# Attention scores in one kernel: the negative maxima of ten more blocks in 26 are written by VectorE instead of multiplied in by TensorE

**Trace summary.** The page is one execution under the profiler, slowest core; times in us unless marked ns, Lnnn a source line. Parts: engine busy times, 40 slices in busy tenths (PEclk is TensorE's granted clock), DMA queues, the critical chain, the costliest instruction groups (busy, mean ns, idle before and its releaser), DMA issues.

```text
span 961.9 us, 31452 instructions
## 1 busy us (share of the span) xinstructions
PE 900.8 (94%) x14355; PEld 535.6 (56%) x14386; DVE 612.5 (64%) x661; ACT 730.5 (76%) x862; POOL 824.4 (86%) x474
## 2 busy tenths in 40 slices
PE   4997899999999999999999999999999999999884
PEld 3322465566656565656566666656566656665551
DVE  5657666766676666666676666676676666673404
ACT  5667787878787877878787878787787877787753
POOL 6546798999889998999899988999899989999980
PEclk9669999999999999999999999999999999999998
DMA  7000000000000000000000000000000000000000
GB/s 200 1 1 1 1 3 2 2 2 3 2 2 2 2 3 2 2 3 2 3 2 2 2 2 3 2 2 2 2 2 3 2 3 2 24 3 2 2 2 22
DMA packets 7436, 7.86 MB, mean 8 GB/s; under 512 B 1352, under 2 KB 6600, under 8 KB 7304
## 3 DMA queue, kind: packets, MB, share of 16 engines
q1 hardware_dynamic: 7160, 5.07, 2.0%
q10 hardware_dynamic: 144, 0.79, 0.3%
HBM read 5.33 MB, written 0.52 MB: 6 GB/s over the span
## 4 chain that ended last, share of the span: by engine, by line
PE 77%; DVE 9%; POOL 7%; ACT 5%; issue 1%; DMA 1%; ACTq 0%; DVEq 0%
PE sc L558 23%; PE acc L595 11%; PE mx L456 10%; PE acc L597 9%; PE acc L600 9%; POOL prob_lo L381 7%; DVE part_max L1005 5%; PE sc L581 4%; PE bank L440 2%; ACT sc L836 1%; PE sc L522 1%; PE bank L444 1%; PE bank L442 1%; PE sc L524 1%; PE sc L523 1%
## 5 line engine op out<-in xcount | busy, mean ns | idle before, releaser
L381 POOL TENSOR_TENSOR prob_lo<-prob 128x1024 bf16<-128x1024 f32 (+1 forms) x416 | 762.8, 1862 | 62.3 <-ACT prob L817 59.1
L1005 DVE TENSOR_REDUCE part_max<-mx 128x1 f32<-128x1024 f32 x384 | 469.6, 1223 | 238.0 <-PE mx L456 237.5
L817 ACT ACTIVATE prob<-sc 128x1024 f32<-128x1024 f32 (+1 forms) x416 | 397.7, 1006 | 132.3 <-PE sc L581 132.2
L595 PE MATMUL acc<-V,prob 128*128 128x65 bf16 x3264 | 306.6, 194 | 8.7 <-POOL prob_lo L381 6.3
L597 PE MATMUL acc<-V,prob 128*128 128x64 bf16 x3264 | 304.7, 195 | 0.0
L595 PEld LDWEIGHTS acc<-V,prob 128*128 128x128 bf16 x3264 | 228.4, 99 | 64.1 <-issue 38.6
L558 PE MATMUL sc<-q_hi,K 64*128 64x512 bf16 x1632 | 248.6, 377 | 8.2 <-ACT sc L836 8.2
L597 PEld LDWEIGHTS acc<-V,prob 128*128 128x128 bf16 x3264 | 232.5, 97 | 0.0
L600 PE MATMUL acc<-V,prob_lo 128*128 128x65 bf16 x3264 | 231.7, 194 | 0.0
L836 ACT CAST sc<-shift 128x1024 f32<-128x1024 bf16 (+1 forms) x207 | 203.6, 984 | 6.6
L456 PE MATMUL mx<-K,q_hi 64*128 64x512 bf16 (+1 forms) x896 | 163.9, 363 | 11.6 <-DVE part_max L1005 8.1
(11 more groups left out here) (169 smaller groups left out, 490.1 us busy)
## 6 DMA issues: line engine op xcount, KB each, us to landing
V<-in_ctx_dram SPq DMA_DIRECT2D x1, 864.0 KB
V<-in_ctx_dram ACTq DMA_DIRECT2D x1, 768.0 KB, 5.0
V<-in_ctx_dram SPq DMA_DIRECT2D x1, 768.0 KB, 7.7
V<-in_x_dram SPq DMA_DIRECT2D x2, 256.0 KB, 6.2
V<-in_L_xattn_Wo_dram SPq DMA_DIRECT2D x2, 256.0 KB, 10.9
ctx_lo<-in_x_dram SPq DMA_DIRECT2D x1, 512.0 KB, 5.4
V<-in_L_xattn_Wq_dram SPq DMA_DIRECT2D x1, 256.0 KB, 6.2
out_dram<-xnT_lo SPq DMA_DIRECT2D x1, 256.0 KB, 2.3
```

What stands on the lines that cost most here:

```text
L381: pool.tensor_tensor(prob_lo[:, s, :], prob[:, s, :], prob_hi[:, s, :], ALU.subtract).then_inc(lo_pool, 1)
L595: pe.matmul(acc4[:, qt, :], hi, V[:, off:off + DH + 1], start=t == 0 and qt == 0, stop=False, skip_group_check=True)
L817: act.activation(prob[:, slots(step), :], sc[step % 2][:, 0:len(tiles_of(step)), :], ACT.Exp, scale=SCALE).then_inc(p_ready, 1)
L1005: dve.tensor_reduce(part_max[:, qts[0], piece:piece + 1], mx[:, :, :], AX.XY, ALU.max).then_inc(mx_taken, 1)
```

**Old kernel.**

- Median of the timed runs: 958.78 us
- Profiled execution: 963.71 us, span 961.9 us
- Mean granted clock of TensorE: 0.976
- TensorE matmul busy: 900.8 us (94%)
- GpSimd busy: 824.4 us (86%)
- ScalarE busy: 730.5 us (76%)
- VectorE busy: 612.5 us (64%)
- Chain that ended last: PE 77%, DVE 9%, POOL 7%, ACT 5%

**Reference program.**

```python
q = (x @ Wq).reshape(B, Nq, H, D)            # x: layer norm of 1024 x 128, 8 heads of 64
k = (context @ Wk).reshape(B, Nkv, H, D)     # context: 6404 x 96
v = (context @ Wv).reshape(B, Nkv, H, D)
sim = jnp.einsum('bihd,bjhd->bhij', q, k) * SCALE
attn = jax.nn.softmax(sim, axis=-1)
out = jnp.einsum('bhij,bjhd->bihd', attn, v).reshape(B, Nq, H * D)
return out @ Wo + bo                         # then a residual, a layer norm and a small gated network
```

**Modification.** In ten of each 26 blocks (two groups) the even step is seeded as well, now by VectorE: it copies `shift` into `sc[0]` behind the second maximum of the block before, and the block's two products by `ones` fall away. `SEED_BLOCKS` holds the blocks for the first and the second half of the queries, which makes 80 blocks of 208. The extra work that a block carries is set by its number: head transposes in block 2, the output product in 3, the Q part in 5, K parts in 7, 9 and 11 of the first half and in 1, 4, 6 and 8 of the second.

```diff
+SEED_BLOCKS = [[1, 3, 6, 8, 10, 12], [1, 9, 11, 12]]
...
 def is_seeded(step):
 
-    return step > 1 and step % 2 == 1
+    g, s = step // STEPS, step % STEPS
+    return step > 1 and (s % 2 == 1 or s // 2 in SEED_BLOCKS[g % HALVES])
+
+
+EVEN_SEEDS = [step for step in range(0, N_STEPS, 2) if is_seeded(step)]
...
                 if is_seeded(step):
-                    pe.wait_ge(seeded, step // 2)
+                    if step % 2 == 1:
+                        pe.wait_ge(seeded, step // 2)
+                    else:
+                        pe.wait_ge(seeded_even, EVEN_SEEDS.index(step) + 1)
...
                     m = pe.matmul(sc[step % 2][:, a, :], ones[half_rows(a), :], shift[half_rows(a), g % 2, :],
-                                  start=False, stop=step != 1, skip_group_check=True)
+                                  start=False, stop=False, skip_group_check=True)
...
+            def seed(step):
+
+                g = step // STEPS
+                if step == 2:
+                    dve.wait_ge(rows_kept, 1)
+                elif step % STEPS == 2:
+                    dve.wait_ge(bank_free, USE["ROWS", g] + 1)
+                dve.wait_ge(p_ready, step - 1)
+                dve.tensor_copy(sc[0][:, :, :],
+                                shift[:, g % 2:g % 2 + 1, :].broadcast_to([P, 2, QG])).then_inc(seeded_even, 1)
+
...
                 if not final:
                     reduce_max(g + 1, 2 * b + 1)
+                if b + 1 in SEED_BLOCKS[half]:
+                    seed(2 * block_n + 2)
```

More of the change, by code:

```diff
@@ L254, in build @@
         seeded = sem("seeded")
+        seeded_even = sem("seeded_even")
         mx_taken = sem("mx_taken")
```

**Outcome.** The kernel now needs 1.8% more time.

The changed kernel takes 973.68 us (median of 11 runs, 972.29 to 985.03) against 955.67 us (median of 10) in the same measurement: 18.0 us more, a ratio of 1.0185 with a 95% interval of 1.0133 to 1.0238. Both kernels' executions fall into two clusters some 10 us apart, with mean granted clocks of 0.969 to 0.976 in the longer ones and 0.985 to 0.993 in the shorter ones, and the profiled execution of before (963.71 us) is of the upper cluster and that of after (974.34 us) of the lower, so that their spans differ by only 10.6 us, and medians or periods inside the loop are compared here instead.

A forecast was written before the change was run, and what follows sets the result against it. The prediction took TensorE to bound the steady loop, about 3.64 us a block. It summed +1.3 us per 26 blocks, seven times +9, plus 1 to 2 for the last two groups: 958.8 + 10.5 is 969 us, range 957 to 977.

The forecast's parts named there:

- The write costs about 1.1 us net: VectorE's added 128x1024 write behind a block's second maximum: 1.1 us net of overlap, from a 1.16 us f32 pass.
- The rival that a bf16 source would make it 0.7 us: VectorE's write takes 0.7 us, fits almost everywhere, group starts lose nothing: about 950 us; no chance of its own given.
- The start of a group loses 0.55 us: At group starts, 0.49 us is free and the write lengthens VectorE's chain by about 0.55 us, twice in 26 blocks.
- A block behind a bare block loses about 0.45 us: After bare blocks, room 0.68 us: write about 0.44 us late, products restart slower; each of two blocks loses about 0.45.
- Behind the head transposes: In the block after the head transposes, with room of 0.94 us, the loss is about 0.2 us.
- behind the short K part: In the block after the short K part, the change breaks even.
- Where the write fits, behind a full Q or K part: After full K or Q parts, room 1.45 us: the write fits and 0.22 us is gained, four blocks of 26.
- The sum: All gains and losses over 26 blocks of the loop: +1.3 us, seven times +9 us.
- The last head and the first group: Last two groups have little Q or K work and GpSimd sets much of their end: 1 to 2 us added.

**Why the prediction had the direction right and the loss too small.**

The changed kernel is 18.0 us slower (955.67 to 973.68 us, ratio 1.0185). A group is one head with half of the queries, 13 blocks. The main cause is the length of the write that VectorE now makes in order behind its second maximum of a block: 1.218 us for 128x1024. Half of the 80 writes stand where VectorE has not that much room before TensorE or VectorE's own next maximum needs it. With only those 40 writes (group starts, after the head transposes, after bare blocks, which carry no extra work) the kernel took 972.14 us at its lowest against 953.03; with only the other 40, behind Q or K parts, it was level with the kernel before (ratio 1.0008); with all 80 writes in place but narrowed to 128x128, 0.284 us each, it took 952.31 us against 954.73.

Point by point:

- **The write costs about 1.1 us net.** Right: it runs 1.218 us, and the instruction behind it starts 0.09 us before its end. I had taken the price from a pass of 1024 f32 elements at 1.16 us. The rival that a bf16 source would make it 0.7 us and the kernel faster did not come about. The Trainium skill, "VectorE: DVE Perf Modes", section "Why PSUM operands drop a tier", says that any PSUM operand caps VectorE at twice its base rate, and fp32 at the base rate itself. The trace agrees: the writes of 128 and of 1024 elements into f32 banks are 934 ns apart, 1.04 ns an element, while a bf16 to bf16 copy of 96x1024 out of PSUM in the prologue took 0.68 us in all.
- **The start of a group loses 0.55 us.** Right, though the terms written down (1.1 less 0.49 us free) make 0.61: the period from block 0 to block 1 rose by 0.55 us in the first half of the queries and by 0.61 in the second (by 0.55 there too, against the kernel with writes only behind Q and K parts). Reduction, write, reduction and division now follow each other on VectorE, where TensorE's maximum products used to fit between the two reductions.
- **A block behind a bare block loses about 0.45 us.** Right in the sum, in part by luck: the terms (0.44 late, 0.17 for the restart, less 0.22) make 0.39, and the two places rose by 0.36 and 0.61 us, 1.0 together for 0.9 forecast. One idle time, 0.68 us, was taken for both, and before the second it was 0.58. Behind the head transposes it was 0.11 + 0.15 us for 0.2 (0.11 by the same terms), and behind the short K part +0.06 for 0.
- **Where the write fits, behind a full Q or K part, the block gains the 0.22 us that TensorE no longer spends.** Wrong, and this is the step that failed. Three of the four blocks gained 0.01 us. TensorE's two groups of maximum products (`mx`) in a block share one pair of banks, so the second must wait until VectorE has reduced the first: 0.43 us from the start of the first to the start of its reduction (448.11 to 448.54), 1.23 us of reduction and 0.05 to the second make 1.71 us. Before, TensorE's own work let the second start 1.74 us after the first (447.74 to 449.48), and without the shift products it would be 1.52. So the round trip let the second start 0.03 us earlier and not 0.22. In the block whose reductions are short (0.71 us) the 0.22 us did come. With reductions of half the columns, 0.69 us, the two starts were 1.52 us apart (437.19 to 438.71), and the same blocks went from 3.63 to 3.42 us a block. I had read the gapless chain of before as "TensorE binds", and overlooked that a second path was only 0.03 us shorter.
- **The sum.** Forecast +1.3 us per 26 blocks; measured +2.2, of which 0.6 is the gain that didn't come and the rest, 0.3, the small excesses above. Seven times that is 15.4 us for 9.
- **The last head and the first group.** I added 1 to 2 us for the last two groups. The first of them, with no Q or K work, lost 2.6 us over its 12 periods, 1.75 of it already with only the writes that elsewhere stand behind Q and K parts, which this group doesn't have. In the first group I had seen nothing special, and it took 3.1 us more than in the run with writes only behind Q and K parts (54.5 and 51.4 us), of which the usual start and block 3 explain 0.8. The 15.4, these 2.6 and the 2.3 left of the 3.1 make 20.3 us, against 18.0 by the medians and 19.0 between the lowest runs (953.26 and 972.29); the difference stays open.

So 969 us was forecast and 973.68 measured, inside the range of 957 to 977: right in the mechanism of the loss, wrong in that half of the writes would pay something back. The time came out nearer than the working deserves. The forecast added 10.5 us to 958.8, the median of two runs 11 us apart; the kernel before took 955.67 in the final measurement, and the loss was 18.0.

**What to carry to other kernels.**

Before work is taken off the engine that a chain shows as gapless, measure the next shorter path between the same two points; here a buffer round trip (product, reduction, product into the same banks) was within 0.03 us of it and kept the gain, and with the writes nearly free GpSimd's own rate, 3.73 us a block, came onto the chain where blocks take 3.63. When work moves to an engine that runs in order, look at the idle time before its next instruction at each place: 1.22 us fit into 1.45 us and cost nothing, and cost 0.4 to 0.6 us where 0.49 to 0.68 was free. A share of 64% busy said nothing of either.

**What the runs showed of the hardware.**

A stall in the first group went with a second fall of TensorE's granted clock. Two stretches of after and then the same of the kernel with writes only behind Q and K parts (length, busy us of PE, of its weight loads, DVE, ACT and POOL, granted clock, DMA share, GB/s):

```profile
102.00:104.00 2.00, 2.00 (x14) 0.59 (x11) 0.62 (x1) 1.43 (x2) 0.48 (x1) 0.59 0.00 0
104.00:106.00 2.00, 2.00 (x42) 2.00 (x43) 1.23 (x1) 1.63 (x2) 2.00 (x2) 0.56 0.00 0
```

```profile
102.00:104.00 2.00, 2.00 (x42) 1.29 (x39) 1.50 (x2) 1.75 (x2) 1.60 (x2) 1.00 0.00 0
104.00:106.00 2.00, 2.00 (x36) 1.23 (x34) 1.31 (x2) 1.32 (x3) 2.00 (x2) 1.00 0.04 8
```

In both the clock was at its lower level (1.2 of 2.4 GHz) for a few microseconds around 97 us. In after it fell again at about 103 us, a little behind the first write of the loop (100.28 to 101.50), for which TensorE had stood idle for 0.74 us. From 100 to 102 us it was busy 0.84 us in after and 1.05 in the other kernel. The kernel with writes at starts and bare blocks only shows the second fall too (0.50 from 104 to 106 us), the changed kernel with short reductions shows one unbroken low stretch through that block instead (0.50 from 88 to 96 us), and the one with the narrow write has no second fall. The two stretches of after at 0.59 and 0.56 are 1.7 us less of full-speed clock, an estimate from these rows. That would be most of the 2.3 us that the first group lost beyond the usual terms, but no run took the fall away with the full write in place, so the link is argued and not shown.

The prologue, which the change leaves as it was, has a fall of its own in some executions. One stretch of the profiled executions of before and of after:

```profile
40.00:60.00 20.00, 20.00 (x60) 4.34 (x59) 11.22 (x13) 10.12 (x19) 7.34 (x7) 0.50 0.01 1
```

```profile
40.00:60.00 20.00, 16.68 (x81) 5.19 (x80) 15.38 (x18) 15.66 (x30) 11.05 (x10) 1.00 0.00 1
```

The loop's first reduction of a maximum then started at 106.25 us in the one and at 95.61 in the other. What decides it stays open.
